# Attention pooling on one core: layer 2's crossed part waits for each half of its gate, the last score is split, the loop's head is not placed

## The chip, the cores and the metric

One core of a Trainium2 chip runs the whole program. TensorE (PE) does the matmuls; a second row, PEld, shows its weight loads. VectorE is DVE, ScalarE is ACT, GpSimd is POOL, and SyncE (SP) issues most DMA transfers. The metric is the device time of one execution in microseconds (us), as a median of runs.

## The reference, cut to what matters

For 2048 users there are two token sequences (200 tokens of 16 numbers), each with a target vector and a length. A small network scores every token, tokens behind the length get 0, and the tokens are summed with their scores as weights. A second small network (the head) works on the user, the two sums and the two targets.

```python
def dice(x, alpha):
    p = sigmoid(x)
    return p * x + (1.0 - p) * alpha * x
def din_attention(target, seq, length, p):
    inp = concatenate([t, seq, t - seq, t * seq], axis=-1)
    h = dice(inp @ p['aW1'] + p['ab1'], p['aal1'])     # 64 -> 16
    h = dice(h @ p['aW2'] + p['ab2'], p['aal2'])       # 16 -> 8
    score = where(mask, (h @ p['aW3'] + p['ab3'])[..., 0], 0.0)
    return einsum('bl,bld->bd', score, seq)
emb = concatenate([user, pool1, target1, pool2, target2], axis=1)
return mlp(emb, p)                                     # 80 -> 32 -> 16 -> 1
```

## The kernel before

The 4096 sequences are cut into 64 tiles of 64 sequences (`NT` = 64). A tile's tokens lie in `X` as 128 partitions by 8 groups of 200 tokens. The target's share of both layers is folded into weights of its own for every sequence (`W`, spread by DMA) and into biases (`cb1`, `cb2`). `dice` is split: the part linear in layer 1's input goes straight from the tokens into layer 2 (`linear2`), and only the gated rest (`G1`, a Silu by ACT) goes through the second weights (`BD2`). For layer 2 the linear part comes back on DVE, which forms `H2` = ratio * x2 + Silu(x2), line 608; this is called the gate here. It has two halves, one for each PSUM bank of `x2`. POOL multiplies by the mask (`Hm`, line 702), PE makes the scores (`sc`), and DVE multiplies scores and tokens and sums them over the tokens (line 616, eight instructions for a tile, into `pooled`).

PE works in slots, written by `slot(s)`. In slot s it does, in this order, the crossed part of layer 2 of tile s-1 (`layer2_crossed`: those of `linear2`'s products in which half r of the tile meets bank 1-r), the first half of layer 1 of tile s (`layer1_narrow`, lines 753 and 760), the rest of layer 2 of tile s-1 (lines 798, 786 and 807), the second half of layer 1 (`layer1_wide`, lines 770 and 777), and the scores of tile s-2 (`score`, lines 816 and 822). Each float32 matmul stands in the trace as two matmuls and two weight loads, so a full slot has 140 of each.

The crossed part overwrites `x2`, which the gate of tile s-2 reads; so it waits for the gate, both halves at once: `pe.wait_ge(h2_done, gated)`. ACT's Silu of layer 2 (line 421) and the gate follow the end of layer 2 in the slot before.

Slots 0 to 2 and 63 to 65 are written out; slots 3 to 62 are a loop on PE alone, of 10 turns of 6 slots (`TURN`). [...] In the loop, waits compare with registers, which `count` prepares; `first_wait` puts a wait on a constant that always holds ahead of them.

The head works on two column ranges, cut by `T_HEAD` after tile 28 of 32 (of each of the two sequence sets). In slot 64, behind the scores of tile 62, PE does the first head layer of range 0 and all of range 1 but the term that needs the last pooled columns; slot 65 holds the scores of tile 63. Then come the last term, head layers 2 and 3, and stores of the result from SP and ACT (`store_rows`: one DMA for each range and row, so four on each queue).

Of the kernel before, what the change touches and what calls it, by code (L numbers as in the profile page):

```python
# [22 lines left out]
NT = 2 * B // TU  # L23
NG, NU = 8, 8
# [24 lines left out]
RX = 6  # L49

M_DIRECT = 2 * TM
T_HEAD = [0, NT // 2 - 4, NT // 2]
HCOLS = [NU * t for t in T_HEAD]


# [50 lines left out]
def build(nc, tokens_t, tokens_r, targets, lens, heads, params, cbig, chot, y_out):  # L106
# [5 lines left out]
    with ExitStack() as ctx:  # L112
# [6 lines left out]
        def sem(name):  # L119
            return ctx.enter_context(nc.semaphore(name))  # L120
# [90 lines left out]
        bias1_stored, bias2_stored, mask_stored, y_stored = (  # L211
            sem(n) for n in ("bias1_stored", "bias2_stored", "mask_stored", "y_stored"))
        cb_first, cb_second, lensf_ready = sem("cb_first"), sem("cb_second"), sem("lensf_ready")
        rows_ready, lens_spread, lens_taken, first_masks = (
            sem(n) for n in ("rows_ready", "lens_spread", "lens_taken", "first_masks"))

# [35 lines left out]

        def store_rows(queue, n, j):
            lo, hi = T_HEAD[n] // 2, T_HEAD[n + 1] // 2
            for z in range(2):
                row = 2 * j + z
                queue.dma_start(y_out[row:row + 1, 32 * lo:32 * hi].rearrange("o (t q u) -> (o q) t u", q=4, u=NU),
                                yo[j:NG:2, z, lo:hi, :]).then_inc(y_stored, 16)

        @block.sync  # L260
        def _(sp):
# [113 lines left out]
            for n in range(2):  # L375
                sp.wait_ge(y_ready, n + 1)
                store_rows(sp, n, 0)
            sp.wait_ge(y_stored, 2 * 16 * 4)

        @block.scalar  # L380
        def _(act):
# [69 lines left out]
        def _(dve):  # L451
# [148 lines left out]
            for s in range(1, NT + 2):  # L600
                t = s - 1
                if t < NT:
                    if t >= 2:
                        dve.wait_ge(hm_done, t - 1)
                    for b in range(2):
                        half = slice(b * W2C, b * W2C + W2C)
                        dve.wait_ge(silu2_done, 2 * t + b + 1)
                        nc.vector.scalar_tensor_tensor(  # L608
                            out=H2[:, t % 2, half], in0=x2[:, b, 0:W2C], scalar=ratio[:, A_2:A_2 + 1],
                            in1=G2[:, t % 2, half], op0=ALU.mult, op1=ALU.add).then_inc(h2_done, 1)  # L610
                t = s - 2
                if t >= 0:
                    dve.wait_ge(sc_done, t + 1)
                    for u in range(NU):
                        a, b, c = u // 4, u // 2 % 2, u % 2
                        last = nc.vector.tensor_tensor_reduce(  # L616
                            out=junk[:, u], in0=sc[:, 2 * c + a, b * L:b * L + L], in1=X[:, t % RX, u * L:u * L + L],
                            scale=1.0, scalar=0.0, op0=ALU.mult, op1=ALU.add,
                            accum_out=pooled[:, t * NU + u:t * NU + u + 1])
                    last.then_inc(ttr_done, 1)  # L620
                if s == 1:
                    masks(2, 3)
                if s == 2:
                    masks(3, 4).then_inc(mask_ready, 1)
                if s == 24:
                    head_parameters()
# [85 lines left out]
        def _(pe):  # L712
# [69 lines left out]
            def linear2(t, r, b, **flags):  # L782
                for c in range(2):
                    for a in range(2):
                        q, u = 2 * c + a, 4 * a + 2 * b + c
                        last = mm(x2[32 * q:32 * q + 32, b, r * L:r * L + L], weights(t, r, u, 2, 3),  # L786
                           X[64 * r:64 * r + 64, t % RX, u * L:u * L + L], skip_group_check=True, **flags)
                return last

            def layer2_crossed(t):  # L790
                for r in range(2):
                    last = linear2(t, r, 1 - r, start=True, stop=False)
                last.then_inc(lin2_done, 1)

            def layer2(t):
# [14 lines left out]
                                      [:, :, c, :], start=False, stop=True, skip_group_check=True)  # L810
                last.then_inc(x2_done, 1)

            def score(t):
                for r in range(2):
                    for q in range(4):
                        mm(sc[64 * r:64 * r + 64, q, 0:W2C].rearrange("p (b l) -> p b l", b=2),  # L816
                           b3s[32 * q:32 * q + 32, :],
                           M2[32 * q:32 * q + 32, t // TM % RM, t % TM, :].rearrange("p (b r l) -> p b r l", b=2, r=2)[:, :, r, :],
                           start=True, stop=False, skip_group_check=True)
                for r in range(2):  # L820
                    for q in range(4):
                        last = mm(sc[64 * r:64 * r + 64, q, 0:W2C].rearrange("p (b l) -> p b l", b=2),  # L822
                                  W3s[32 * q:32 * q + 32, :],
                                  Hm[32 * q:32 * q + 32, t % 2, :].rearrange("p (b r l) -> p b r l", b=2, r=2)
                                  [:, :, r, :], start=False, stop=True, skip_group_check=True)
                last.then_inc(sc_done, 1)

            def head1(n, terms):

# [49 lines left out]
            def first_wait(turn):  # L879

                if turn is not None:
                    pe.wait_ge(hot_in, 16)
# [18 lines left out]
            def slot(s, turn=None):  # L901
                if 1 <= s <= NT:
                    t = s - 1
                    gated = count(2 * t, turn, 12)
                    first_wait(turn)
                    if t == 0:
                        pe.wait_ge(c2_evac, 2)
                    else:
                        pe.wait_ge(h2_done, gated)
                    layer2_crossed(t)  # L910
                if s < NT:
                    evacuated = count(2 * s, turn, 12)
                    loads(s, turn)
                    first_wait(turn)
                    wait_for_loads(s, turn)
                    if s < TW:
                        pe.wait_ge(first_w, s + 1)
                    if s == 0:
                        pe.wait_ge(lens_taken, 2)
                    if s >= 1:  # L920
                        pe.wait_ge(silu1_done, evacuated)
                    layer1_narrow(s, 0)
                if 1 <= s <= NT:
                    t = s - 1
                    crossed, activated = count(t + 1, turn, 6), count(2 * t + 2, turn, 12)
                    first_wait(turn)
                    if t == 0:
                        pe.wait_ge(bd2_ready, 1)
                        pe.wait_ge(cb_in[0], loads_of_biases(0))
                    pe.wait_ge(lin2_done, crossed)  # L930
                    pe.wait_ge(silu1_done, activated)
                    layer2(t)

                    count(2 * s + 1, turn, 12), count(s - 2, turn, 6), count(s - 1, turn, 6)
                if s < NT:
                    evacuated = count(2 * s + 1, turn, 12)
                    first_wait(turn)
                    pe.wait_ge(silu1_done, evacuated)
                    layer1_wide(s, 1)
                if s >= 2:  # L940
                    t = s - 2
                    pooled_before, masked = count(t, turn, 6), count(t + 1, turn, 6)
                    if t == 0:
                        pe.wait_ge(w3_ready, 1)
                    else:
                        pe.wait_ge(ttr_done, pooled_before)
                    pe.wait_ge(hm_done, masked)
                    score(t)
                    if turn is not None and s + 1 < TW + TURN:

                        count(2 * s, turn, 12), count(2 * s + 2, turn, 12), count(s + 1, turn, 6)
                        loads(s + 1, turn)
                if s == NT:
                    pe.wait_ge(users_in, 16 * 16)
                    pe.wait_ge(mb_ready, 3)
                    pe.wait_ge(m_ready, 7)
                    pe.wait_ge(ttr_done, NT // 2 + T_HEAD[1])
                    head1(0, [None, 0, 1, 2, 3, 4]).then_inc(hid1_done, 1)
                    pe.wait_ge(h2_done, 2 * NT)
                    head1(1, [None, 0, 1, 2, 4])  # L960

            turns = (NT - TW) // TURN
            for s in range(TW):
                slot(s)
            with nc.Fori(0, turns, engines=[mybir.EngineType.PE], head_slot={mybir.EngineType.PE: 0}) as turn:
                for s in range(TW, TW + TURN):
                    slot(s, turn)
            for s in range(TW + TURN * turns, NT + 2):
                slot(s)

            pe.wait_ge(ttr_done, NT)
            head1(1, [3]).then_inc(hid1_done, 1)
            for n in range(2):
# [65 lines left out]
```

## Time and profile before

| | us |
|---|---|
| median of 3 runs | 356.62 (356.11 to 357.5) |
| the profiled execution | 355.34 |
| its span, first to last instruction | 353.5 |
| mean granted TensorE clock in it | 0.979 |

The span is what the trace covers; the profiled execution's own time is 1.84 us more. Its rows are in microseconds from the span's start. The ends of matmuls are modelled, and a wait is put down to the event that came last.

### The profile page before, as it was taken

The numbers are of one execution on the slowest core, as the hardware profiler recorded it, in microseconds if no ns is written. First come the engines' busy times: TensorE is split into PE (matmuls) and PEld (weight loads), VectorE is DVE, ScalarE is ACT, GpSimd is POOL, SyncE is SP. The second block draws the span as 40 slices with busy tenths as digits, with TensorE's granted clock in tenths as the row PEclk, the third lists the DMA queues.
The fourth block names the chain that finished last, engine by engine and source line by source line (L and its number), as shares of the span: only waits on it lengthen the run. The fifth ranks groups of instructions, "written<-read, shape, count | busy, mean of one in ns | idle before, by whom it ended". The sixth has DMA issues, their size and how long they took to land.

```text
span 353.5 us, 21206 instructions
## 1 busy us (share of the span) xinstructions
PE 323.5 (91%) x9062; PEld 210.6 (60%) x9062; DVE 256.1 (72%) x1267; ACT 173.3 (49%) x279; POOL 180.2 (51%) x206
## 2 busy tenths in 40 slices
PE   4785889699999999999999999999999999999963
PEld 3643555466666667656766666666666666666541
DVE  6889357467777787787777777777778777777861
ACT  1353234355555555555555555555555555555511
POOL 2618176345556665555776555556665553333310
PEclk9999699999999999999999999999999999999995
DMA  6565567975976977979789799797697697874000
GB/s 208 205 149 196 189 175 257 268 223 118 308 220 178 335 208 215 310 200 258 226 212 302 182 269 265 179 326 240 156 344 197 198 310 220 235 258 130 5 2 1
DMA packets 51125, 74.94 MB, mean 212 GB/s; under 512 B 36356, under 2 KB 38804, under 8 KB 51092
## 3 DMA queue, kind: packets, MB, share of 16 engines
q1 hardware_dynamic: 50228, 74.10, 71.6%
q10 hardware_dynamic: 864, 0.47, 0.5%
q8 instruction: 13, 0.21, 0.2%
q14 instruction: 20, 0.16, 0.2%
HBM read 66.30 MB, written 2.24 MB: 194 GB/s over the span
## 4 chain that ended last, share of the span: by engine, by line
PE 88%; DVE 4%; issue 4%; DMA 1%; ACT 1%; SPq 0%; ACTq 0%; DVEq 0%
PE x L786 17%; PE x L760 14%; PE x L807 12%; PE x L777 12%; PE sc L822 12%; PE sc L816 5%; PE x L770 5%; PE x L753 4%; PE x L798 3%; DVE junk L616 1%; DVE Mc L497 1%; PE x L848 1%; DVE H L608 1%; DMA k<-in_params 1%; PE sc L725 1%
## 5 line engine op out<-in xcount | busy, mean ns | idle before, releaser
L702 POOL TENSOR_TENSOR Hm<-H,M 128x800 f32<-128x800 f32 x64 | 110.7, 1729 | 144.1 <-issue 79.1
L411 ACT ACTIVATE G<-x 128x800 f32<-128x800 f32 x128 | 107.3, 839 | 123.3 <-PE x L760 116.9
L616 DVE CUSTOM_DVE_ANT_0 junk<-sc,X 128x200 f32<-128x200 f32 x512 | 151.6, 362 | 17.3 <-PE sc L822 17.3
L608 DVE SCALAR_TENSOR_TENSOR H<-x,ratio,G 128x400 f32<-128x400 f32 x128 | 75.2, 629 | 68.0 <-ACT G L421 68.0
L786 PE MATMUL x<-X,W 64*32 64x200 f32 x2048 | 81.0, 351 | 8.5 <-issue 4.9
L786 PEld LDWEIGHTS x<-X,W 64*32 64x32 f32 x2048 | 46.6, 142 | 51.0 <-issue 48.1
L421 ACT ACTIVATE G<-x 128x400 f32<-128x400 f32 x128 | 57.5, 501 | 30.2 <-PE x L807 30.2
L807 PE MATMUL x<-G,BD 64*32 64x400 f32 x1024 | 64.0, 503 | 1.3 <-issue 1.3
L760 PE MATMUL x<-X,W 64*32 64x200 f32 x2048 | 63.4, 342 | 1.1 <-issue 1.1
L777 PE MATMUL x<-X,W 64*64 64x200 f32 x1024 | 54.9, 332 | 0.0
L822 PE MATMUL sc<-Hm,W3s 32*64 32x400 f32 x1024 | 54.6, 494 | 0.0
L760 PEld LDWEIGHTS x<-X,W 64*32 64x32 f32 x2048 | 49.0, 138 | 2.3 <-issue 1.5
L777 PEld LDWEIGHTS x<-X,W 64*64 64x64 f32 x1024 | 45.7, 193 | 0.3
L616 DVE DVE_READ_ACCUMULATOR2_ANT pooled<- 128x1 f32 x512 | 42.6, 83 | 0.0
L661 POOL TENSOR_TENSOR Wt<-tT,Dall 128x192 f32<-128x192 f32 x64 | 34.1, 533 | 5.3 <-DVE BDc L534 5.3
L665 POOL TENSOR_TENSOR Wc<-Wt,Dall 128x192 f32<-128x192 f32 x64 | 33.5, 524 | 5.0
L770 PEld LDWEIGHTS x<-hot,cb 64*64 64x64 bf16 x256 | 7.3, 103 | 43.5 <-issue 39.7
L798 PE MATMUL x<-hot,cb 64*32 64x400 bf16 x512 | 29.2, 336 | 1.7 <-issue 1.5
L753 PE MATMUL x<-hot,cb 64*32 64x400 bf16 x512 | 26.1, 339 | 2.9 <-DMA cb<-C3a 1.9
L807 PEld LDWEIGHTS x<-G,BD 64*32 64x32 f32 x1024 | 27.0, 109 | 2.4 <-issue 2.0
L816 PE MATMUL sc<-M,b3s 32*64 32x400 bf16 x512 | 24.0, 352 | 0.5 <-DVE pooled L616 0.5
L770 PE MATMUL x<-hot,cb 64*64 64x400 bf16 x256 | 23.4, 356 | 1.0 <-ACT G L411 1.0
(104 smaller groups left out, 130.1 us busy)
## 6 DMA issues: line engine op xcount, KB each, us to landing
X<-in_tokens_t SPq DMA_DIRECT2D x64, 800.0 KB, 6.9
M<-mask_rows SPq DMA_DIRECT2D x30, 400.0 KB, 6.4
W<-Wc SPq DMA_DIRECT2D x160, 36.0 KB
mask_rows<-Mc SPq DMA_DIRECT2D x2, 800.0 KB, 5.9
cb<-bias_parts SPq DMA_DIRECT2D x42, 4.5 KB
cb<-bias_parts SPq DMA_DIRECT2D x40, 9.0 KB
bias_parts<-C3a SPq DMA_DIRECT2D x2, 192.0 KB, 2.5
big<-in_cbig ACTq DMA_DIRECT2D x1, 333.5 KB, 3.0
```

What stands on the lines that cost most here:

```text
L411: nc.scalar.activation(G1[:, s % 2, a].rearrange("p (n m) -> p n m", n=2), x1[:, :, 0:W2C], ACT.Silu).then_inc(silu1_done, 1)
L421: nc.scalar.activation(G2[:, t % 2, b * W2C:b * W2C + W2C], x2[:, b, 0:W2C], ACT.Silu).then_inc(silu2_done, 1)
L608: nc.vector.scalar_tensor_tensor(out=H2[:, t % 2, half], in0=x2[:, b, 0:W2C], scalar=ratio[:, A_2:A_2 + 1], in1=G2[:, t % 2, half], op0=AL ...
L616: last = nc.vector.tensor_tensor_reduce(out=junk[:, u], in0=sc[:, 2 * c + a, b * L:b * L + L], in1=X[:, t % RX, u * L:u * L + L], scale=1. ...
L702: nc.gpsimd.tensor_tensor(Hm[:, t % 2], H2[:, t % 2], M2[:, t // TM % RM, t % TM], ALU.mult).then_inc(hm_done, 1)
L760: last = mm(x1[at:at + 32, r, c * L:c * L + L], weights(t, r, u, m, m + 1), X[64 * r:64 * r + 64, t % RX, u * L:u * L + L], start=False, s ...
L770: mm(x1[64 * b:64 * b + 64, r, 0:W2C], cb1[64 * r:64 * r + 64, t // TC % RC, t % TC, col:col + 64], hot[64 * r:64 * r + 64, :], start=True ...
L777: last = mm(x1[64 * b:64 * b + 64, r, c * L:c * L + L], weights(t, r, u, 0, 2), X[64 * r:64 * r + 64, t % RX, u * L:u * L + L], start=Fals ...
L786: last = mm(x2[32 * q:32 * q + 32, b, r * L:r * L + L], weights(t, r, u, 2, 3), X[64 * r:64 * r + 64, t % RX, u * L:u * L + L], skip_group ...
L807: last = mm(x2[32 * q:32 * q + 32, b, 0:W2C].rearrange("p (r l) -> p r l", r=2), BD2[64 * b:64 * b + 64, :], G1[64 * b:64 * b + 64, t % 2, ...
L816: mm(sc[64 * r:64 * r + 64, q, 0:W2C].rearrange("p (b l) -> p b l", b=2), b3s[32 * q:32 * q + 32, :], M2[32 * q:32 * q + 32, t // TM % RM, ...
L822: last = mm(sc[64 * r:64 * r + 64, q, 0:W2C].rearrange("p (b l) -> p b l", b=2), W3s[32 * q:32 * q + 32, :], Hm[32 * q:32 * q + 32, t % 2, ...
```

## The change

Three things are edited. The crossed part is done bank by bank: first bank 0 (tile half 1) behind a wait for the gate's first half, then bank 1 (tile half 0) behind a wait for its second half. At the end, the head's cut moves from tile 28 to tile 30, range 1's early terms move behind the last scores, the last scores are made in two halves of two banks (the first needs four of tile 62's eight pooling instructions, and four of tile 63's pooling instructions need only it), and range 1's result is stored with one DMA on each queue where there were two. The loop is opened without a fixed position.

```diff
-T_HEAD = [0, NT // 2 - 4, NT // 2]
+T_HEAD = [0, NT // 2 - 2, NT // 2]
@@ store_rows
+            if hi - lo == 1:
+                queue.dma_start(y_out[j::2, 32 * lo:32 * hi].rearrange("j (q u) -> q j u", u=NU),
+                                yo[0:NG, j, lo, :]).then_inc(y_stored, 16)
+                return
...
-            sp.wait_ge(y_stored, 2 * 16 * 4)
+            sp.wait_ge(y_stored, 16 * 4 + 16 * 2)
@@ DVE, pooling of tile t
-                    dve.wait_ge(sc_done, t + 1)
+                    if t < NT - 1:
+                        dve.wait_ge(sc_done, t + 1)
                     for u in range(NU):
+                        if t == NT - 1 and u == 0:
+                            dve.wait_ge(half_scored, 1)
+                        if t == NT - 1 and u == 4:
+                            dve.wait_ge(sc_done, t + 1)
...
+                        if t == NT - 2 and u == 3:
+                            last.then_inc(half_pooled, 1)
@@ PE
-            def layer2_crossed(t):
-                for r in range(2):
-                    last = linear2(t, r, 1 - r, start=True, stop=False)
+            def layer2_crossed(t, gated, turn):
+                for b in range(2):
+                    first_wait(turn)
+                    if t == 0:
+                        pe.wait_ge(c2_evac, b + 1)
+                    else:
+                        pe.wait_ge(h2_done, gated[b])
+                    last = linear2(t, 1 - b, b, start=True, stop=False)
                 last.then_inc(lin2_done, 1)
...
-            def score(t):
+            def score(t, banks=range(4)):
...
@@ slot
-                    gated = count(2 * t, turn, 12)
-                    first_wait(turn)
-                    if t == 0:
-                        pe.wait_ge(c2_evac, 2)
-                    else:
-                        pe.wait_ge(h2_done, gated)
-                    layer2_crossed(t)
+                    gated = [count(2 * t - 1, turn, 12), count(2 * t, turn, 12)] if t else None
+                    layer2_crossed(t, gated, turn)
...
-                    score(t)
+                    if t < NT - 1:
+                        score(t).then_inc(sc_done, 1)
+                    else:
+                        pe.wait_ge(half_pooled, 1)
+                        score(t, (0, 2)).then_inc(half_scored, 1)
+                        pe.wait_ge(ttr_done, t)
+                        score(t, (1, 3)).then_inc(sc_done, 1)
...
-                    pe.wait_ge(h2_done, 2 * NT)
-                    head1(1, [None, 0, 1, 2, 4])
@@ the loop, and behind the last slot
-            with nc.Fori(0, turns, engines=[mybir.EngineType.PE], head_slot={mybir.EngineType.PE: 0}) as turn:
+            with nc.Fori(0, turns, engines=[mybir.EngineType.PE]) as turn:
...
+            pe.wait_ge(h2_done, 2 * NT)
+            head1(1, [None, 0, 1, 2, 4])
             pe.wait_ge(ttr_done, NT)
             head1(1, [3]).then_inc(hid1_done, 1)
```

## Rows read from the trace of the kernel before

**Rows 1.** The page: span, and the chain that ended last, by engine.
```profile
span 353.5 us, 21206 instructions
...
PE 88%; DVE 4%; issue 4%; DMA 1%; ACT 1%; SPq 0%; ACTq 0%; DVEq 0%
```

**Rows 2.** Waits of the whole run: engine, line, releaser; total us, times, longest.
```profile
PEld x L786 <- issue: 48.1, 61, 5.6
```

**Rows 3.** Timeline, one slot: start us, us, engine, line, op, tiles, count, idle before.
```profile
168.08 0.60 PE L786 MATMUL x<-X,W 64*32 64x200 f32 x16
...
171.44 1.18 DVE L608 SCALAR_TENSOR_TENSOR H<-x,ratio,G 128x400 f32<-128x400 f32 x2 [0.89 <-ACT G L421]
...
171.88 0.85 PE L822 MATMUL sc<-Hm,W3s 32*64 32x400 f32 x16
...
172.76 0.60 PE L786 MATMUL x<-X,W 64*32 64x200 f32 x16
...
173.12 0.41 PE L753 MATMUL x<-hot,cb 64*32 64x400 bf16 x8
```

**Rows 4.** Windows of lines 822 (two) and 786 (two): (x) counts matmuls under way.
```profile
171.87:171.91 0.04, 0.03 (x8) 0.04 (x11) 1.00 1.59 480
172.21:172.25 0.04, 0.04 (x16) 0.00 (x0) 1.00 0.35 80
...
172.86:172.94 0.08, 0.08 (x8) 0.08 (x16) 1.00 0.89 240
172.95:173.05 0.10, 0.10 (x16) 0.06 (x7) 1.00 0.69 192
```

**Rows 5.** Timeline, PE, the first slot of a turn.
```profile
158.54 0.60 PE L786 MATMUL x<-X,W 64*32 64x200 f32 x16
159.11 0.36 PE L753 MATMUL x<-hot,cb 64*32 64x400 bf16 x8
```

**Rows 6.** Timeline, PE, loop's first slot; windows of all engines (granted clock third from right).
```profile
36.47 0.93 PE L786 MATMUL x<-X,W 64*32 64x200 f32 x16 [4.90 <-issue]
43.45 0.60 PE L786 MATMUL x<-X,W 64*32 64x200 f32 x16
...
36.20:41.70 5.50, 5.23 (x104) 3.14 (x108) 0.15 (x1) 1.02 (x2) 0.00 (x0) 0.53 0.76 274
41.70:72.40 30.70, 25.79 (x727) 16.00 (x728) 18.14 (x91) 13.60 (x23) 16.59 (x21) 1.00 0.79 219
```

**Rows 7.** Waits of PE's matmuls from 36 to 73 us, second and last of five.
```profile
PE x L798 <- issue: 1.5, 1, 1.5
...
PE x L753 <- issue: 0.8, 1, 0.8
```

**Rows 8.** Instruction queue in the DMA view of 30:36.2, 36.2:72.4, 72.4:75; packets, MB, share.
```profile
q8 instruction: 1, 0.02, 1.0%
...
q8 instruction: 6, 0.10, 1.1%
...
q8 instruction: 1, 0.02, 2.2%
```

**Rows 9.** Window of all engines ahead of the loop (DMA share second from right).
```profile
28.00:29.00 1.00, 1.00 (x54) 0.90 (x43) 1.00 (x2) 0.52 (x1) 1.00 (x2) 1.00 0.06 18
```

**Rows 10.** Timeline of the end.
```profile
336.68 1.71 POOL L702 TENSOR_TENSOR Hm<-H,M 128x800 f32<-128x800 f32 x1 [2.06 <-issue]
...
339.30 0.30 PEld L840 LDWEIGHTS x<-big,mb_rows 1*128 1x128 f32 x4 [0.29 <-issue]
...
340.65 0.38 PE L816 MATMUL sc<-M,b3s 32*64 32x400 bf16 x8
...
341.83 0.37 DVE L616 CUSTOM_DVE_ANT_0 junk<-sc,X 128x200 f32<-128x200 f32 x1 [3.00 <-PE sc L822]
...
348.85 2.77 SPq L257 DMA_DIRECT2D y<-yo  x4
348.85 3.04 ACTq L257 DMA_DIRECT2D y<-yo  x4
```

More of the change, by code:

```diff
@@ L213, in build @@
         cb_first, cb_second, lensf_ready = sem("cb_first"), sem("cb_second"), sem("lensf_ready")
+        half_pooled, half_scored = sem("half_pooled"), sem("half_scored")
         rows_ready, lens_spread, lens_taken, first_masks = (
@@ L811, in layer2 @@
                 last.then_inc(x2_done, 1)
-            def score(t):
+            def score(t, banks=range(4)):
                 for r in range(2):
-                    for q in range(4):
+                    for q in banks:
                         mm(sc[64 * r:64 * r + 64, q, 0:W2C].rearrange("p (b l) -> p b l", b=2),
@@ L820, in score @@
                 for r in range(2):
-                    for q in range(4):
+                    for q in banks:
                         last = mm(sc[64 * r:64 * r + 64, q, 0:W2C].rearrange("p (b l) -> p b l", b=2),
@@ L825, in score @@
                                   [:, :, r, :], start=False, stop=True, skip_group_check=True)
-                last.then_inc(sc_done, 1)
+                return last
             def head1(n, terms):
@@ L944, in slot @@
                         pe.wait_ge(w3_ready, 1)
-                    else:
+                    elif t < NT - 1:
                         pe.wait_ge(ttr_done, pooled_before)
                     pe.wait_ge(hm_done, masked)
-                    score(t)
+                    if t < NT - 1:
[5 more added lines that the diff above has]
+                        score(t, (1, 3)).then_inc(sc_done, 1)
                     if turn is not None and s + 1 < TW + TURN:
-                        count(2 * s, turn, 12), count(2 * s + 2, turn, 12), count(s + 1, turn, 6)
+                        count(2 * s - 1, turn, 12), count(2 * s, turn, 12), count(2 * s + 2, turn, 12)
+                        count(s + 1, turn, 6)
                         loads(s + 1, turn)
```

## The prediction, made before the result

> **What bounds the kernel now.** I read the page first. The chain of work is PE for 88% of the span, and DVE, whose gate the change is about, for 4% [rows 1]. That makes PE look full and the gate harmless. The waits say something else: PE's weight loads stood idle 61 times before line 786, 48.1 us in all [rows 2], once for each slot. They are put down to issue, so the timeline of one slot has to name the cause.
>
> There [rows 3] the gate's two halves run from 171.44 to 172.62. The crossed part's first matmul starts at 172.76, so PE starts 0.14 us behind the gate's end. Was PE busy until then? The modelled ends say so (171.88 and 0.85 give 172.73), but starts are the better witness. The sixteen matmuls of line 822 start in two groups of eight: eight are under way by 171.91, sixteen by 172.25, about 0.34 apart [rows 4]. The array was free for others at about 172.55, and the next matmul came at 172.76. PE stood some 0.2 us in this slot, waiting for the gate's second half.
>
> From one crossed part to the next is 4.68 us (168.08 to 172.76 [rows 3]): crossed part, narrow layer, layer 2, ACT's Silu, the gate, crossed part. This ring sets the slot; the rest of PE's work fits into it with 0.2 to spare. What follows the gate's second half in the ring counts in full in every slot.
>
> Two stretches outside the steady state matter too. At the loop's entrance PE stood 4.90 us for issue [rows 6], and while the loop ran for the first time four more such waits fell, 1.5 to 0.8 us each, 4.7 in all [rows 7]: instructions were arriving just in time. At the end, PE is between the last scores and what they need.
>
> **The crossed part.** Its sixteen matmuls also go by eights. At 172.94 only eight are under way, at 173.05 sixteen [rows 4], and the eight of line 753 start at 173.12 [rows 3]. So from the gate's end on, the ring holds two groups, 0.36 us from 172.76 to 173.12. In the code's order one group is a tile half, so one bank. After the change the first group needs the gate's first half, which is done at about 172.03 (half of 1.18), half a microsecond before PE is free. It fits into the 0.2 us in which PE stands; the ring then holds one group, which I take at 0.19, the slower of the spacings (172.76 to about 172.95). Gain 0.17 a slot. Bounds: nothing, and 0.21, the whole idle time, since then PE itself is the bound.
>
> The added wait has all of PE's later work queued behind it, as the single wait had. The first wait is long satisfied; no row shows its price, and 0.14, the price of the wait that is paid now, is its upper bound, covered by the half microsecond ahead of it. Were that cover gone, the gain would be 0.03. In a turn's first slot line 753 starts 0.57 behind the crossed part and not 0.36 [rows 5]: PE's sequencer is busy with registers and waits. Only the shorter issue helps there, and I take 0.06 (0 to 0.17). A turn gains 5 x 0.17 + 0.06 = 0.91; I take 0.88, as one more slot of each turn has extra waits. Nine turns at full pace give 7.9; the first turn waits for instructions anyway, and I count 0.3 for it and the slots written out. Sum 8.2, bounds 0 and 11.4 (0.2 in 57 slots).
>
> [...]
>
> **The loop's head.** The branch onto the placed head cost 4.90 us. The instruction queue brought one packet from 30 to 36.2, six until 72.4 and one more after that [rows 8]: the loop's body takes seven packets, the last of them perhaps in part, and the one that PE waited for is the head's own. [...]
>
> Without the placed head the code runs on in the block it is in, and that one is loaded. What is late next is the following packet, which would come when the head's came, usable at about 36.4. PE will have done the rest of its block by then: a turn of 28.1 us (6 x 4.68) in some 6.75 packets is 4.2 us a block, and the head lies not far into it (below; I take 0.8 us), so 3.4 us are left. The entrance is then left at about 31.6, PE runs to 35 and stands 1.4. The four later stands, up to 1.5 long, left the clock at 1.00 from 41.7 to 72.4 [rows 6], so I count no slow clock. Gain 7.2 - 1.4 = 5.8; the four later waits move with other transfers and may take some of it, so I take 5.0. Bounds: 0, if every block waits for its packet and the earlier start is given back, and 7.2.
>
> **The end.** The last scores (line 816) start at 340.65, behind range 1's early terms, which begin at 339.30; POOL's mask product is done at 338.39 [rows 10]. With these terms moved behind the scores, and range 0's terms 0.16 longer for 240 columns in place of 224 (12 matmuls, scaled by columns, an estimate), the scores start at about 339.5: 1.15 earlier. The first half of the scores has one group of eight of line 822 where the whole has two, so DVE's pooling starts 0.34 sooner; the other half is ready before DVE has done four of its eight. The moved terms lie under that pooling (eight instructions, the first of 0.37 [rows 10]), and cost up to 1.35 if it did not cover them. Head layers 2 and 3 of range 0 grow by 1/14, which I put at 0.15. The stores are issued one behind the other: four take 2.77 on SP and 3.04 on ACT [rows 10], so one fewer saves 0.7. Sum 1.15 + 0.34 - 0.15 + 0.7 = 2.0, bounds 1.2 and 2.4.
>
> **Sum.** 8.2 + 5.0 + 2.0 = 15.2. The profiled execution took 355.34 (353.5 of span and 1.84 around it), which gives 340.1. The runs shown have a median of 356.62, 1.28 above the profiled one; I add that: 341.4.
>
> **Rivals.**
> *The body needs an eighth packet.* This one makes the kernel slower. From an unplaced start the seven packets' worth may touch eight blocks. If the ninth, asked for in advance, then drives out the head's block, each of the nine returns to the head pays what the entrance paid: 9 x 4.9 = 44 us, and 65 with the slow clock; less 15, the time is 386 to 406. It decides as soon as the head lies further into its block than the last of the seven leaves free. The request for the packet at the entrance seems to come late: at 28 to 29 the DMA engines were busy for 0.06 [rows 9], and a request made then would have been answered at once. So the block began after 29, and the head, at 30.7, is at most 1.7 us of 4.2 into it. The room in the seventh packet is unknown, from nothing to a whole one. That gives 1 in 5 for an eighth packet (an offset of 0 to 0.4 of a block against room of 0 to 1), and no row says whether nine fit: eight stayed, for no packet came after the eighth until the loop ended. I take 0.12.
> [...]
> *The groups overlap after all* or the first half delays the last scores: crossed gain 0, time 341.4 + 8.2 = 349.6. For it speaks that the ends are modelled; against it the starts by eights in every stage. 0.08.
> *The entrance only moves its wait* to the next block's packet: gain 0 there, 346.4. For it speak the four later waits. 0.09.
> *Transfers become the bound*: the ring gets 4% shorter and the loads no faster. No wait of PE for a load in the steady slots is shown now; 0.03, in the range already, at about 346.
>
> **How the numbers follow.** The forecast has the rest, 0.68, and its own range is 338 to 345. The two cases with one part missing end at 346.4 and 349.6. Range 337 to 350, which leaves out the eighth packet (0.12) and little more; its low end is all upper bounds nearly reached (11.4, 7.2 and 2.4 give 335.6). I take 0.5% as what a measurement can tell. Faster by more than that: 0.86; within: 0.02; slower: 0.12, all of it the eighth packet.
>
> **What would show it.** Right: crossed parts 4.51 apart in the steady slots; line 786's sixteen matmuls in two groups with the first eight close behind line 822 and line 753 about 0.19 behind the second; no 4.9 us wait ahead of the loop and a clock near 1 in the first slot; no packets on the instruction queue between the first turn and the last; three stores on each queue. Wrong: 4.68 again means that the groups overlap. A long issue wait once in 28 us with packets beside it means the eighth packet. A wait of 3 us or more some 3 us into the loop means that the entrance's cost has only moved.

## The result, and the profile after

The changed kernel takes 351.5 us, the median of 6 runs (350.2 to 353.7), beside 356.6 before (6 runs, 356.1 to 357.5): a ratio of 0.986 with an interval of 0.982 to 0.990. It is faster by 5.1 us where 15.2 were forecast, and lies 1.5 us above the range. The profiled execution took 352.04 with a span of 350.2, against 355.34 and 353.5. The spans differ by 3.3; the rest of the 5.1 is where the profiled executions lie in their sets (before 1.26 under the median of its set, after 0.54 above).

The span and the chain by engine and by line, of the changed kernel, beside [rows 1]:

```profile
span 350.2 us, 21263 instructions
...
PE 85%; DVE 5%; DMA 4%; SPq 3%; issue 1%; ACT 1%; DVEq 0%
PE x L800 17%; PE x L774 12%; PE x L827 12%; PE x L791 12%; PE sc L842 12%; PE sc L836 5%; PE x L784 5%; PE x L767 4%; PE x L818 3%; DVE junk L628 2%; DMA mask_rows<-Mc 2%; DVE Mc L504 2%; SPq L286 2%; DMA w<-in_params 1%; PE x L868 1%
```

"Issue" fell from 4% to 1%, and DMA rose from 1% to 4%: the store of the masks to memory stands in the chain, with the DVE masks ahead of it and SP behind it. That is the first place to look. Lines have moved: 786 is now 800 (crossed part, diagonal part), 753 and 770 are 767 and 784, 816 and 822 are 836 and 842, the gate's 608 is 615, and the pooling's 616 is 628.

**Where the 3.3 us came from.** Two marks cut both traces: the first crossed part of the loop's second turn, and the scores of tile 62. In the timeline of the kernel before they are:

```profile
73.34 0.43 PE L786 MATMUL x<-X,W 64*32 64x200 f32 x8
...
335.15 0.38 PE L816 MATMUL sc<-M,b3s 32*64 32x400 bf16 x8 [0.51 <-DVE pooled L616]
```

and in that of the changed kernel:

```profile
31.35 0.40 PE L800 MATMUL x<-X,W 64*32 64x200 f32 x4
...
72.63 0.40 PE L800 MATMUL x<-X,W 64*32 64x200 f32 x4
...
333.22 0.38 PE L836 MATMUL sc<-M,b3s 32*64 32x400 bf16 x8 [0.53 <-DVE pooled L628]
```

Up to the second turn 0.71 was gained (73.34 to 72.63), in the steady turns 1.22 (261.81 to 260.59), from the last scores but one to the end 1.37 (18.35 to 16.98). The loop was entered 5.12 earlier than in [rows 6] (31.35 for 36.47), and 4.4 of that were lost again within one turn.

**The steady slot.** From 80 to 320 us both kernels ran at a granted clock of 1.00, with the DMA engines busy for 0.83 (before) and 0.84 (after) of the time. One slot of PE's timeline before:

```profile
205.67 0.61 PE L786 MATMUL x<-X,W 64*32 64x200 f32 x16
...
208.30 0.36 PE L770 MATMUL x<-hot,cb 64*64 64x400 bf16 x4
...
209.46 0.85 PE L822 MATMUL sc<-Hm,W3s 32*64 32x400 f32 x16
210.35 0.61 PE L786 MATMUL x<-X,W 64*32 64x200 f32 x16
```

and after:

```profile
204.21 0.70 PE L800 MATMUL x<-X,W 64*32 64x200 f32 x16
...
206.92 0.36 PE L784 MATMUL x<-hot,cb 64*64 64x400 bf16 x4
...
208.08 0.85 PE L842 MATMUL sc<-Hm,W3s 32*64 32x400 f32 x16
208.87 0.69 PE L800 MATMUL x<-X,W 64*32 64x200 f32 x16
```

The slot went from 4.68 to 4.66. The crossed part does start earlier behind the scores, 0.79 behind line 842 where it was 0.89. But the wide layer (784) starts 2.71 behind the crossed part where it was 2.63. So 0.10 was won at the wait and 0.08 was given back before the middle of the slot. The next rows show how. First the gate in another slot, from the timeline of all engines, changed kernel:

```profile
165.57 1.18 DVE L615 SCALAR_TENSOR_TENSOR H<-x,ratio,G 128x400 f32<-128x400 f32 x2 [0.89 <-ACT G L428]
```

Its halves end near 166.16 and at 166.75. Then windows of line 800 in the same slot; (x) counts the matmuls under way or started:

```profile
166.75:166.81 0.06, 0.04 (x4) 0.04 (x5) 1.00 0.32 60
...
166.87:166.93 0.06, 0.06 (x8) 0.06 (x13) 1.00 0.07 17
...
166.98:167.03 0.05, 0.05 (x12) 0.05 (x9) 1.00 0.09 20
...
167.07:167.16 0.09, 0.09 (x16) 0.04 (x3) 1.00 0.41 34
```

Four groups of four, where [rows 4] had two of eight. A half is four calls and leaves eight records, so each call runs as two passes (with one half alone, in a run below, its two passes start 0.20 apart). Their order is: first pass of the early half (166.77), first pass of the late half (166.89), second pass of the early half, second pass of the late half. The late half starts 0.14 behind the gate's end, as the whole did before (172.62 to 172.76 [rows 3]), and still has both its passes to do. The early half has merely run ahead of it. Nothing left the ring.

The 0.14 itself is a price paid in the loop. Slot 63 is written out behind it, and there waits compare with constants and not with registers. In the timeline of the kernel before:

```profile
326.71 1.18 DVE L608 SCALAR_TENSOR_TENSOR H<-x,ratio,G 128x400 f32<-128x400 f32 x2 [0.88 <-ACT G L421]
...
327.14 0.85 PE L822 MATMUL sc<-Hm,W3s 32*64 32x400 f32 x16
...
327.94 0.61 PE L786 MATMUL x<-X,W 64*32 64x200 f32 x16
...
332.54 0.60 PE L786 MATMUL x<-X,W 64*32 64x200 f32 x16
```

The crossed part starts 0.80 behind the scores and 0.05 behind the gate's end (327.89), and the slot takes 4.60 (327.94 to 332.54). That is 0.08 less than in the loop, four times what the split gave. The changed kernel's slot 63 takes 4.59 (325.99 to 330.58). No run takes the registers alone out of the loop, so what in the loop's form costs this is not shown.

**The first turn.** Waits of PE's matmuls from 28 to 76 us, changed kernel (total, times, longest):

```profile
PE x L767 <- DMA cb<-bias_parts: 6.0, 1, 6.0
PE x L774 <- issue: 2.1, 2, 1.7
```

The 4.9 us issue wait ahead of the loop [rows 6], which the kernel before had with `head_slot={PE: 0}` (the placed head), is gone, and a wait of 6.0 for the biases of tile 6 has appeared. SP's timeline in the same stretch tells why they are late:

```profile
36.28 1.38 SPq L359 DMA_DIRECT2D mask_rows<-Mc  x2
43.24 0.59 SPq L292 DMA_DIRECT2D M<-mask_rows  x1
...
44.57 6.05 SPq L286 DMA_DIRECT2D W<-Wc  x8
50.66 1.32 SPq L276 DMA_DIRECT2D cb<-bias_parts  x2
52.02 0.75 SPq L279 DMA_DIRECT2D cb<-bias_parts  x2
```

From 37.7 to 43.2 SP waits for the stored masks before it may load them back. Behind that wait stand the weights (6.05 us of issuing) and then the biases; the last are issued at 52.8, and PE goes on at 54.14. PE waited from 48.1, and the clock fell with it (PE, PEld, DVE, ACT, POOL busy; granted clock; DMA share):

```profile
52.00:54.00 2.00, 0.00 (x0) 0.00 (x0) 0.00 (x0) 0.00 (x0) 0.00 (x0) 0.50 0.04 14
```

**The end.** From the timeline of the changed kernel, beside [rows 10]:

```profile
337.51 0.40 PE L836 MATMUL sc<-M,b3s 32*64 32x400 bf16 x8
...
338.62 0.37 DVE L628 CUSTOM_DVE_ANT_0 junk<-sc,X 128x200 f32<-128x200 f32 x1 [1.74 <-PE sc L842]
...
341.38 0.98 PE L874 MATMUL sc<-big,mb_rows 1*128 1x240 f32 x2
...
346.25 1.43 SPq L264 DMA_DIRECT2D y<-yo  x2
...
347.72 0.65 SPq L259 DMA_DIRECT2D y<-yo  x1
```

From tile 62's scores to the last scores it was 5.50 and is 4.29: 1.21 earlier. From these to the pooling 1.18 became 1.11. From the pooling to the stores 7.02 became 7.63, from the stores to the end 4.65 became 3.95. Sum 1.21 + 0.07 - 0.61 + 0.70 = 1.37.

### The profile page after: what moved, and what is told of

It reads as the page before. It is cut to its first block, busy times and chain, and to the rows that moved or that the text cites. A ratio compares the mean times of both kernels' runs of the same rounds, so it can differ in the third digit from the quotient of the medians.

```text
span 350.2 us, 21263 instructions
## 1 busy us (share of the span) xinstructions
PE 326.4 (93%) x9062; PEld 214.6 (61%) x9062; DVE 256.0 (73%) x1267; ACT 173.2 (49%) x279; POOL 180.0 (51%) x206
## 3 DMA queue, kind: packets, MB, share of 16 engines
q1 hardware_dynamic: 50224, 74.10, 72.6%
## 4 chain that ended last, share of the span: by engine, by line
PE 85%; DVE 5%; DMA 4%; SPq 3%; issue 1%; ACT 1%; DVEq 0%
PE x L800 17%; PE x L774 12%; PE x L827 12%; PE x L791 12%; PE sc L842 12%; PE sc L836 5%; PE x L784 5%; PE x L767 4%; PE x L818 3%; DVE junk L628 2%; DMA mask_rows<-Mc 2%; DVE Mc L504 2%; SPq L286 2%; DMA w<-in_params 1%; PE x L868 1%
## 5 line engine op out<-in xcount | busy, mean ns | idle before, releaser
L800 PE MATMUL x<-X,W 64*32 64x200 f32 x2048 | 90.6, 351 | 0.9 <-DVE H L615 0.9
L800 PEld LDWEIGHTS x<-X,W 64*32 64x32 f32 x2048 | 50.7, 143 | 42.1 <-issue 39.2
L827 PE MATMUL x<-G,BD 64*32 64x400 f32 x1024 | 66.7, 503 | 0.0
L774 PE MATMUL x<-X,W 64*32 64x200 f32 x2048 | 64.7, 342 | 2.1 <-issue 2.1
L774 PEld LDWEIGHTS x<-X,W 64*32 64x32 f32 x2048 | 49.5, 138 | 3.7 <-issue 2.8
L791 PEld LDWEIGHTS x<-X,W 64*64 64x64 f32 x1024 | 45.6, 193 | 0.3
L767 PE MATMUL x<-hot,cb 64*32 64x400 bf16 x512 | 29.4, 339 | 8.1 <-DMA cb<-bias_parts 6.0
L827 PEld LDWEIGHTS x<-G,BD 64*32 64x32 f32 x1024 | 29.1, 109 | 1.3 <-issue 0.7
L818 PE MATMUL x<-hot,cb 64*32 64x400 bf16 x512 | 29.5, 336 | 0.1
```

The costliest lines, as they stand in the source:

```text
L767: mm(x1[at:at + 32, r, 0:W2C], cb1[64 * r:64 * r + 64, t // TC % RC, t % TC, col:col + 32], hot[64 * r:64 * r + 64, :], start=True, stop=F ...
L774: last = mm(x1[at:at + 32, r, c * L:c * L + L], weights(t, r, u, m, m + 1), X[64 * r:64 * r + 64, t % RX, u * L:u * L + L], start=False, s ...
L791: last = mm(x1[64 * b:64 * b + 64, r, c * L:c * L + L], weights(t, r, u, 0, 2), X[64 * r:64 * r + 64, t % RX, u * L:u * L + L], start=Fals ...
L827: last = mm(x2[32 * q:32 * q + 32, b, 0:W2C].rearrange("p (r l) -> p r l", r=2), BD2[64 * b:64 * b + 64, :], G1[64 * b:64 * b + 64, t % 2, ...
```

## The experiments

**One part at a time.** Three kernels each take one part of the change into the kernel before. The first takes the crossed part:

```
-                for r in range(2):
-                    last = linear2(t, r, 1 - r, start=True, stop=False)
+                for b in range(2):
+                    first_wait(turn)
...
+                        pe.wait_ge(h2_done, gated[b])
+                    last = linear2(t, 1 - b, b, start=True, stop=False)
...
```

> The kernel before with only the crossed part taken bank by bank (placed loop head and old end kept). Groups theory (the prediction's: the two halves follow each other on the array, so one group of 0.17 leaves the ring): crossed parts 4.51 apart in the steady slots, about -8 us in all. Overlap theory (the halves lie on different tiles of the array and run side by side; what the ring pays is the two passes of each matmul on its own tile, which the late half still pays): 4.66 to 4.68 apart, -0.5 to -1.5 us in all, and the narrow layer's first lanes still about 0.36 behind the late half's first matmul.

Ratio 0.995 (0.992 to 0.998), so 1.7 us less (0.6 to 2.8). The steady slot is 4.66 in its trace. That is a little more than the 0.5 to 1.5 of the overlap theory, which lies within the interval; the groups theory's 8 is out.

The second leaves the loop's head where it falls:

```
-with nc.Fori(0, turns, engines=[mybir.EngineType.PE], head_slot={mybir.EngineType.PE: 0}) as turn:
+with nc.Fori(0, turns, engines=[mybir.EngineType.PE]) as turn:
```

> The kernel before with only the loop's head left where it falls. Prediction: the 4.9 us issue wait ahead of the loop goes, -5.0 us. Queue theory (what is late next is the bias rows of the third group, which SP issues behind its wait for the stored masks): the issue wait goes, PE stands 4 to 6 us in the first turn for the biases of tile 6, the first turn ends at 71.5 to 72.5, and -0.5 to -1.5 us in all.

Ratio 0.995 (0.993 to 0.998), 1.75 us less (0.9 to 2.6), just over the queue theory's 1.5 and far from 5. In its timeline of PE the loop begins as early as in the whole change, and then:

```profile
31.02 0.44 PE L786 MATMUL x<-X,W 64*32 64x200 f32 x8 [0.30 <-DVE H L608]
...
53.89 0.53 PE L753 MATMUL x<-hot,cb 64*32 64x400 bf16 x8 [6.46 <-DMA cb<-bias_parts]
...
74.67 0.43 PE L786 MATMUL x<-X,W 64*32 64x200 f32 x8
```

The stand for the biases belongs to this edit alone. The turn's end came later than the 71.5 to 72.5 expected, later than before even, in this one profiled execution; the timed runs are 1.75 faster all the same.

The third has the end's edits alone (ranges of 60 and 4 tiles, early terms behind the scores, scores in halves, three stores a queue):

```
-T_HEAD = [0, NT // 2 - 4, NT // 2]
+T_HEAD = [0, NT // 2 - 2, NT // 2]
...
-        head1(1, [None, 0, 1, 2, 4])      # in slot NT
+    head1(1, [None, 0, 1, 2, 4])          # behind the last slot
...
```

> The kernel before with only the end's edits (ranges of 60 and 4 tiles, range 1's early terms moved behind the scores, the last scores in halves, one store fewer a queue). Prediction: -2.0 us, of it 1.15 from the earlier scores, 0.34 from the halves, 0.55 behind the pooling. What the trace of the changed kernel suggests: -1.4, of it 1.2 from the earlier scores, 0.07 from the halves and 0.1 behind the pooling.

Ratio 0.995 (0.992 to 0.999), 1.7 us less (0.3 to 3.0); 1.4 and 2.0 both lie in it. The three parts together make 5.1 us, as the whole change does. Each is known to about 1 us, so they add up as far as these intervals can tell.

**What half of the crossed part costs.** The kernel before, with tile half 1 left out of the crossed part:

```
-for r in range(2):
-    last = linear2(t, r, 1 - r, start=True, stop=False)
+last = linear2(t, 0, 1, start=True, stop=False)
...
-                           start=False, stop=False, skip_group_check=True)
+                           start=b == 0, stop=False, skip_group_check=True)
```

In bank 0 the biases of layer 2 (line 797) then begin the sum.

> The kernel before without the eight crossed matmuls of tile half 1 (bank 0; the output lacks that part of layer 2). The other eight still wait for the whole gate. Groups theory: one group less in the ring, crossed parts 4.51 apart and about -10 us. Overlap theory: these eight ran beside the others, the slot stays within 0.04 of 4.68 and the time within 2.5 us of before.

Ratio 0.998 (0.995 to 1.001): 0.8 us for half of the work, where 10 were due if it ran by itself. In PE's timeline of this kernel:

```profile
169.38 0.40 PE L786 MATMUL x<-X,W 64*32 64x200 f32 x4
169.51 0.36 PE L753 MATMUL x<-hot,cb 64*32 64x400 bf16 x4
169.58 0.38 PE L786 MATMUL x<-X,W 64*32 64x200 f32 x4
169.75 0.38 PE L753 MATMUL x<-hot,cb 64*32 64x400 bf16 x4
...
174.04 0.41 PE L786 MATMUL x<-X,W 64*32 64x200 f32 x4
```

With one half alone there are still two groups, 0.20 apart: its first and its second pass. The narrow layer takes the tiles that have nothing to do at once (169.51), and these tiles 0.37 behind the crossed part's start, as it was with both halves (0.36 [rows 3]). The slot is 4.66. What the whole removal is worth, 0.02 a slot, bounds what splitting could be worth.

**The wait for the stored masks.** The changed kernel with the first load of stored masks, and the wait for their store, moved on SP behind the weights and biases of the third group:

```
-if s % TM == 0 and 2 * TM <= s + TM < NT:
+if s % TM == 0 and 2 * TM < s + TM < NT:  # no load for tiles 4 and 5 at s = 2
...
-    if s + TM == M_DIRECT:
-        sp.wait_ge(mask_stored, 32)
...
+if s == TW:                               # behind load_biases of group 2
+    sp.wait_ge(mask_stored, 32)
+    load_masks(M_DIRECT // TM)
```

> The changed kernel with one load moved on SP: the first masks read back from memory (for tiles 4 and 5, with the wait for their store) are loaded behind the weights and biases of the third group and not ahead of tokens 6 and these. Queue theory: the 6 us stand of PE for the biases of tile 6 goes or shrinks below 1.5 us, the first turn ends 4 to 5 us earlier, and the time is 346 to 348. Fetch theory (in the loop's first pass PE is paced by the packets of its instruction queue, about one in 6 us, whatever the loads do): issue waits of as much take the stand's place, the first turn still ends at 71 to 72, and the time stays within 1 us of the changed kernel's.

Ratio to before 0.982 (0.978 to 0.986), median 349.9. PE's waits from 28 to 76 us:

```profile
PE x L828 <- issue: 3.5, 1, 3.5
...
PE x L775 <- issue: 2.9, 1, 2.9
...
PE x L801 <- issue: 0.4, 1, 0.4
```

The wait for the biases is gone, and 6.8 us of issue waits stand in its place. They are waits for instructions: packets of the instruction queue came at 45.6, 53.5 and 61.0, each about 1 us long, and PE went on at 48.19, 55.97 and 63.60, 1.4 to 1.6 us behind the end of each. The second turn starts at 73.45, where the fetch theory had 71 to 72. As a move of the wait it is the fetch theory's case. But the median is 1.6 us below the changed kernel's in the first comparison, beyond the 1 us which that theory allowed and far from 4 to 5. The same move in the kernel before:

> The kernel before with the same load moved. Queue theory: the bias rows come while PE is still behind its late start of the loop, so nothing is gained where the placed head's 4.9 us wait stands: within 1 us of before. If the loads held the first turn of the kernel before as well, it would gain 2 us or more.

Ratio 1.001 (0.998 to 1.004): nothing. PE's waits in the first turn are issue waits alone in its trace, 9.7 us, as they were before (9.6), so there was no wait for the biases to take away.

The changed kernel and the moved load were run again on one chip:

> The changed kernel once more, as the base for the three runs beside it: 351 to 352 us.

> The changed kernel with the mask load moved on SP, once more beside the changed kernel. Fetch theory: within 1 us of it, since waits for instruction packets take the place of the wait for the biases. Queue theory: 4 to 5 us below it.

0.987 (0.984 to 0.991) and 0.982 (0.978 to 0.986), 352.5 (a little above what was expected) and 350.7 us. Twice the move came out 1.6 to 1.8 us lower, with intervals that overlap. The profiles don't show where this lies: their spans are 349.3 and 350.3.

**Is it the packets or the loads that make them late?** The changed kernel with the first turn's transfers cut: of tokens 6 to 11 only 16 partitions of 128, of the weights of groups 2 and 3 one in 16.

```
+n = 16 if 6 <= t < 12 else P
-sp.dma_start(X[:, t % RX, :], tokens_t[t]).then_inc(x_in[t % RX], 16)
+sp.dma_start(X[0:n, t % RX, :], tokens_t[t][0:n]).then_inc(x_in[t % RX], 16)
...
+n = 1 if group in (2, 3) else 16          # W[16 * g:16 * g + n], Wc the same
```

> The changed kernel with the transfers of the loop's first pass cut down: of tokens 6 to 11 only 16 of 128 partitions are loaded, of the weights of groups 2 and 3 one partition in 16 (the output is not that of the whole kernel). SP's order and its wait for the stored masks stay. Contention theory (packets of instructions come late in the first pass because the DMA engines are full of loads): the issue waits go, the stand for the biases of tile 6 stays at 4 to 6 us since SP still issues them behind its wait, and the first turn ends 3 to 6 us earlier than the changed kernel's. Fixed-pace theory (a packet takes some 6 us whatever else moves): the first turn ends where it did, at 71 to 73.

Ratio 0.979 (0.976 to 0.982), 349.1 us. The only wait of PE's matmuls from 28 to 76 us:

```profile
PE x L769 <- DMA cb<-bias_parts: 6.4, 1, 6.4
```

No issue wait is left; the second turn starts at 69.57, 3.06 earlier. With the load moved as well:

> The same cut transfers and the mask load moved as well (the output is not that of the whole kernel). Contention theory: neither packets nor biases hold the first pass, the first turn ends at 61 to 66 and the time is 7 to 11 us below the changed kernel's. Fixed-pace theory: 71 to 73, and the time as the changed kernel's.

Ratio 0.969 (0.965 to 0.972), 345.5 us: 6.9 below the changed kernel of the same set. Its waits, in the same view:

```profile
PE sc L839 <- POOL Hm L719: 1.8, 1, 1.8
PE x L830 <- issue: 0.8, 1, 0.8
PE x L770 <- DMA cb<-bias_parts: 0.5, 1, 0.5
PE x L803 <- DVE H L618: 0.5, 1, 0.5
PE x L770 <- issue: 0.2, 1, 0.2
```

Its second turn starts at 66.38.

Six packets or seven came in each of these first turns. With the loads at work (DMA share 0.80 from 31.3 to 72.6 in the changed kernel) the issue waits were 2.1 us beside the wait for the biases and 6.8 without it; with the loads cut and no long wait for the biases (0.59 from 32.3 to 66.3) they were 1.0. The fixed-pace theory is out. The loads make the packets late; on which part of a packet's way they do it was not tried. The contention theory expected a little more (a second turn by 66, and 7 us or more). The turn still took 34.0 (32.33 to 66.38), where six steady slots take 28.0; the waits above are 3.8 of the difference, and what makes the rest is open.

**A version with less traffic.** The changed kernel with the masks of six tiles made on DVE, so that the first load of stored masks is that of tile 6:

```
-M_DIRECT = 2 * TM
+M_DIRECT = 3 * TM
...
-if s % TM == 0 and 2 * TM <= s + TM < NT:
+if s % TM == 0 and M_DIRECT <= s + TM < NT:
```

> The changed kernel with the masks of six tiles, not four, made on DVE directly, so that the first load of stored masks is that for tiles 6 and 7: it falls behind the weights and biases of the third group in SP's order, and one load of 0.4 MB falls away. If what holds the first pass is packets late among the loads, less traffic gives a little more than the moved load did: 1.5 to 2.5 us below the changed kernel. If DVE's eight more small instructions ahead of the loop lie on the path, they take 1 us of it back.

Ratio 0.982 (0.978 to 0.986), 350.6 us: as the moved load, and no better. By the ratios that is 1.4 to 1.9 us below the changed kernel, the low end of what was expected. Issue waits of 5.9 us are left in its first turn. Both versions came out below both kernels here; against the changed one the intervals still touch.

## Why the prediction was wrong

| part | forecast | in the trace of the whole change | alone |
|---|---|---|---|
| crossed part | 8.2 | 1.2 (steady turns) | 1.7 (0.6 to 2.8) |
| loop's head | 5.0 | 0.7 (up to the second turn) | 1.75 (0.9 to 2.6) |
| end | 2.0 | 1.4 | 1.7 (0.3 to 3.0) |
| sum | 15.2 | 3.3 | 5.1 |

**The crossed part: the step that failed** is "In the code's order one group is a tile half, so one bank". The two groups of eight were seen rightly, but they are the first and the second pass of all eight tiles. The two halves had been side by side all along; the late half pays 0.14 for the gate and 0.36 for its passes with or without the split. So the rival "the groups overlap after all" (0.08) is what happened, but for 1.2 to 1.7 us. The starts could not tell the two readings apart. One number could have: eight calls leave sixteen records. Had the groups been halves, each half's two passes on one tile would have had to start within 0.1 us of each other; with one half alone they start 0.20 apart.

Matmuls on different tiles of the array ran at once here: leaving out four of the eight tiles' work gave 0.02 of the slot's 4.68.

The idle time was overrated too. I gave PE 0.2 us a slot without work; with the early half ready in good time, line 800 still starts 0.79 behind line 842, only 0.10 sooner than before. The other 0.1 is no wait for the gate, since it stays when there is none. And of the 0.14, which I took for the price of the wait, 0.09 is not there in slot 63.

**The loop's head: the step that failed** is "What is late next is the following packet". The wait of 4.9 went as forecast, no eighth packet came, and the loop began 5.1 earlier, close to 31.6. Late next were the biases of tile 6, behind SP's wait for the stored masks. In the trace of before they were issued by 53.3 and the crossed part ahead of tile 6 came at 54.92, so they were on time by little; starting PE 5.1 sooner was bound to meet them. I had listed "transfers become the bound" at 0.03, looked at the steady slots for it, and not at the one turn whose start I moved. The light loads show the second layer: with the biases in time, packets are late instead, and cutting the loads of tokens and weights takes most of that away. Only with both gone, the load moved and the others cut, did the first turn end earlier by as much as I had hoped for: its end came 6.25 before the changed kernel's (72.63 to 66.38), and the time was 6.9 below.

The traces side by side say the same: the start of the first turn does not set its end. The kernel before entered the loop at 36.47 and the second turn at 73.34; the end's edits alone gave 35.47 and 72.64, the load moved in the kernel before 34.59 and 74.34, the crossed part alone 32.80 and 72.42, the unplaced head alone 31.02 and 74.67, the whole change 31.35 and 72.63. Nor is 4.9 a fixed price of the placed head. In other traces with it, PE's issue wait at the entrance was 4.06 (the end's edits alone), 2.50 (the load moved), 2.46 (the crossed part alone) and nothing (half of the crossed part left out). I had priced it from one execution.

Passing from one packet of instructions to the next was mostly hidden with the loads cut (1.0 us of issue waits in a turn of 34.0), and not with them (6.8 in the kernel with the moved load).

The forecast's 7.2 for this part was the wait of 4.90 and 2.3 for the loop's first slot, which took 6.98 at a granted clock of 0.53 [rows 6] where 4.68 is usual. The wait went, but that slot still took 5.75 with the unplaced head alone (31.02 to 36.77) and 5.59 in the changed kernel (31.35 to 36.94), both at 1.00. A block in the forecast is what one packet of the instruction queue brings, some 16 KB (0.13 MB in eight packets, from 30 to 80 us before). How far into its block the head lies, when a packet is asked for, and whether a ninth would drive one out, no run shows: the forecast's 0.8, 3.4 and 1.4 us were estimates. With the unplaced head alone the loop began without an issue wait (31.02, 0.30 for the gate), so the code at its entrance was there.

**The end** was right in kind and within its interval in size. The scores came 1.21 earlier for 1.15 forecast, and the store fewer gave 0.70 for 0.7. The split scores gave 0.07 for 0.34: the same wrong reading of the groups. And the head's layers took 0.61 longer where I had 0.15. Of this 0.35 lies between the starts of lines 874 and 878, at a granted clock of 0.61 (the windows at the end), where before the same step ran at 1.00. The wider range makes little of it: in the trace of the changed kernel's second run, where the clock stayed at 1.00 for longer, this step takes 0.60 (0.57 before), the way from the pooling to the stores takes 6.80 (338.51 to 345.31), 0.22 less than before, and the whole end gains 2.2 (18.35 to 16.18). When the clock falls was no term of my sum, and it differed between two executions of one kernel.

**The range.** Each of the two failures alone had been priced, at 349.6 and 346.4. I had not allowed for both together, which by the same terms gives 341.4 + 8.2 + 5.0 = 354.6. The measured 351.5 lies between that and the range's upper end. Two independent doubts about two large terms should have reached to their sum.

**Left open:** the profiled executions of the unplaced head alone and of the moved load show no gain in span, while their timed runs are 1.6 to 1.8 us faster. The profile is one execution, and the first turn differs from one to the next; which of its waits are shorter in the timed runs is not known.

## What to carry to other kernels

Before a group of matmuls is read as one half of the work, count its records against the calls in the code: where a call leaves two records, groups in the trace can be passes of all tiles and not parts of the list. Leaving that half out, in one run, prices the edit from above. Where a wait at one place is removed, go through the queues that feed the next few slots and ask by how much each was early; in a loop's first pass the instruction packets are one of these queues, and here they came late while loads filled the DMA engines (6.8 us of waits at a share of 0.79). Price a wait that comes once from several executions, not from one.

## What the runs showed of the hardware

Packets of instructions came late when loads filled the DMA engines: 6.8 us of waits in the first turn at a DMA share of 0.79 (moved load), and 1.0 at 0.59, with most of the loads cut as well.

Between the scores and the crossed part some 0.1 us goes by with nothing to wait for. Line 842's two groups, 0.34 apart as those of line 822 were [rows 4], should leave the array at 0.68 (an estimate, twice this spacing); the next matmul starts at 0.79, though its half of the gate ended 0.6 earlier. It is so in slot 63 too (842 at 325.20, 800 at 325.99), so waits on registers don't make it. It is where the tiles change from 32 by 64 to 64 by 32 (the forms of lines 842 and 800); that this is the cause was not tried.

TensorE's clock fell at different distances behind the same work. Windows of the changed kernel's first trace, in the pooling and behind it (PE's busy time first after the length, granted clock third from the right):

```profile
338.60:341.00 2.40, 1.31 (x20) 1.18 (x20) 2.38 (x17) 0.00 (x0) 0.00 (x0) 1.00 0.02 7
...
341.40:342.30 0.90, 0.90 (x5) 0.30 (x3) 0.48 (x2) 0.20 (x1) 0.00 (x0) 0.61 0.00 0
```

and of the trace of its second run:

```profile
338.50:340.90 2.40, 1.30 (x20) 1.17 (x20) 2.39 (x17) 0.00 (x0) 0.00 (x0) 1.00 0.00 0
340.90:343.50 2.60, 2.13 (x17) 1.32 (x18) 1.42 (x4) 0.76 (x3) 0.00 (x0) 1.00 0.00 0
```

In both, PE worked for half of the pooling. In the first, the window from 0.4 us behind it had a granted clock of 0.61; in the second, PE had 1.00 for another 2.6 us. In the kernel before, where PE did nothing in the pooling, the clock stayed at 1.00 for a microsecond behind it (344.20 to 345.20). So how much PE did in the pooling does not decide it; what does, the runs don't tell.
